# The causal mask of an attention maximum moves from TensorE to VectorE, and raw weights land in the place of their low parts

### What does this kernel compute?

```python
# x: (2, 1024, 1024); layer a has 32 heads of 32, causal, with a gated adapter prefix of 10 rows
x = x + attn_a(layernorm(x), ...)
x = x + ffn(layernorm(x), ...)        # dense + LoRA experts with sparsemax routing
x = x + attn_b(layernorm(x), ...)     # 8 heads of 16, not causal
x = x + ffn(layernorm(x), ...)

# in attn_a, where the change acts
q, k = rope(q), rope(k)
scores = einsum('bhqd,bhkd->bhqk', q, k) / sqrt(32)
scores = where(causal, scores, -inf)
y = einsum('bhqk,bhkd->bhqd', softmax(scores), v)
```

### What does the change do?

The mask matmul of the maximum's pass is left out. In the blocks on the diagonal VectorE runs one tensor_tensor_reduce: it adds a mask of 512 float32 columns (zeros, and the triangle in the last 128) to the scores, writes the sum back over them in PSUM, and accumulates the maximum; the other blocks keep tensor_reduce. To make room in SBUF, the raw weights of each of the three projections land where that projection's low part will be, so a load waits for the last projection that reads the low part, not for the previous conversion; `rot` is halved, so a rope step on VectorE waits for the step before it, not for the one before that.

```diff
-        mask_max = keep("mask_max", [P, P], BF16)
...
-        rot = att("rot", [P, T], F32)
-        over_tables = att.at
-        assert over_tables == over_w
+        assert att.at <= over_w
+        att = Region(over_w)
+        over_tables = att.at
         cos = att("cos", [P, T], F32)
         sin = att("sin", [P, T], F32)
-        wq = [att.split(f"wq{p}", [P, CC, P]) for p in range(3)]
-        wq_raw = att("wq_raw", [P, CC, P], F32)
+        wq, wq_raw = [], []
+        for p in range(3):
+            wq.append(att.split(f"wq{p}", [P, CC, P]))
+            wq_raw.append(Region(att.at - CC * P * 4)(f"wq_raw{p}", [P, CC, P], F32))
+        rot = att("rot", [P, HALF], F32)
+        mask_max = att("mask_max", [P, HALF], F32)
...
-            mm = pe.matmul(bank[:, 0:k1 - k0], qst[0:96, j % 4, qt * P:(qt + 1) * P], kst[0:96, j % 4, k0:k1],
-                           start=True, stop=True)
-            if diag:
-                mm = pe.matmul(bank[:, k1 - k0 - P:k1 - k0], ident16[:], mask_max[:], start=False, stop=True,
-                               skip_group_check=True)
-            mm.then_inc(SA.max_ready, 1)
+            pe.matmul(max_bank(n)[:, 0:k1 - k0], qst[0:96, j % 4, qt * P:(qt + 1) * P], kst[0:96, j % 4, k0:k1],
+                      start=True, stop=True).then_inc(SA.max_ready, 1)
...
-            dve.tensor_reduce(m_part[:, j % 2, col:col + 1], max_bank(n)[:, 0:k1 - k0], AX.X,
-                              ALU.max).then_inc(SA.max_used, 1)
+            scores, to = max_bank(n)[:, 0:k1 - k0], m_part[:, j % 2, col:col + 1]
+            if k1 == (qt + 1) * P:
+                dve.tensor_tensor_reduce(out=scores, in0=scores, in1=mask_max[:, HALF - (k1 - k0):HALF], scale=1.0,
+                                         scalar=LOWEST, op0=ALU.add, op1=ALU.max, accum_out=to).then_inc(SA.max_used, 1)
+            else:
+                dve.tensor_reduce(to, scores, AX.X, ALU.max).then_inc(SA.max_used, 1)
...
-            dve.wait_ge(rope_done, n - 2)
+            dve.wait_ge(rope_done, n - 1)
...
-            if not first:
-                sp.wait_ge(SA.w_lo, n)
-            sp.dma_start(wq_raw[:], w_qkv[g, p]).then_inc(SA.w_in, 16)
+            if g:
+                sp.wait_ge(SA.proj_done, proj_count(g - 1, (Q1, K1, V1)[p]))
+                if p:
+                    sp.wait_ge(akv_mm, 2 * (g - 1) + p)
+            sp.dma_start(wq_raw[p][:], w_qkv[g, p]).then_inc(SA.w_in[p], 16)
...
-            pool.wait_ge(SA.w_in, 16 * n + 16)
-            if not first:
-                pool.wait_ge(SA.proj_done, proj_count(g - 1, (Q1, K1, V1)[p]))
-                if p:
-                    pool.wait_ge(akv_mm, 2 * (g - 1) + p)
+            pool.wait_ge(SA.w_in[p], 16 * g + 16)
```

More of the change, by code:

```diff
@@ L59 @@
 MASKED = -1e30
+LOWEST = -3e38
 SCALE_A = HD ** -0.5
@@ L314, in __init__ @@
                 self.aux = sem(f"{n}aux")
-                self.w_in, self.w_hi, self.w_lo = sem(f"{n}w_in"), sem(f"{n}w_hi"), sem(f"{n}w_lo")
+                self.w_in = [sem(f"{n}w_in{i}") for i in range(3)]
+                self.w_hi, self.w_lo = sem(f"{n}w_hi"), sem(f"{n}w_lo")
                 self.proj_done, self.raw_in = sem(f"{n}proj_done"), sem(f"{n}raw_in")
@@ L470, in sp_start @@
             sp_load_x(sp, x_in.rearrange("(t p) c -> p t c", p=P))
-            sp_a_weights(sp, 0, 0, first=True)
+            sp_a_weights(sp, 0, 0)
             sp.dma_start(at_raw[:], adapter).then_inc(at_in, 16)
@@ L495, in pool_start @@
                                base=0, pattern=[[1, P]], channel_multiplier=-1).then_inc(c_set, 1)
-            pool.affine_select(out=mask_max[:], in_=mask_max[:], compare_op=ALU.is_ge, fill=MASKED,
+            pool.affine_select(out=mask_max[:, HALF - P:HALF], in_=mask_max[:, HALF - P:HALF], compare_op=ALU.is_ge, fill=MASKED,
                                **row_minus_column).then_inc(c_set, 1)
@@ L581, in pe_max @@
             qt, k0, k1, _ = HA.max[i]
-            diag = k1 == (qt + 1) * P
-            bank = max_bank(n)
-            mm = pe.matmul(bank[:, 0:k1 - k0], qst[0:96, j % 4, qt * P:(qt + 1) * P], kst[0:96, j % 4, k0:k1],
-                           start=True, stop=True)
-            if diag:
-                mm = pe.matmul(bank[:, k1 - k0 - P:k1 - k0], ident16[:], mask_max[:], start=False, stop=True,
-                               skip_group_check=True)
-            mm.then_inc(SA.max_ready, 1)
+            pe.matmul(max_bank(n)[:, 0:k1 - k0], qst[0:96, j % 4, qt * P:(qt + 1) * P], kst[0:96, j % 4, k0:k1],
+                      start=True, stop=True).then_inc(SA.max_ready, 1)
         def dve_max(dve, g, v, first=False, last=False):
@@ L610, in dve_max @@
             n = max_index(j, i, first)
-            _, k0, k1, col = HA.max[i]
+            qt, k0, k1, col = HA.max[i]
             dve.wait_ge(SA.max_ready, HA.items * hb + n + 1)
-            dve.tensor_reduce(m_part[:, j % 2, col:col + 1], max_bank(n)[:, 0:k1 - k0], AX.X,
-                              ALU.max).then_inc(SA.max_used, 1)
+            scores, to = max_bank(n)[:, 0:k1 - k0], m_part[:, j % 2, col:col + 1]
[4 more added lines that the diff above has]
+                dve.tensor_reduce(to, scores, AX.X, ALU.max).then_inc(SA.max_used, 1)
             if i == HA.n - 1:
@@ L940, in dve_a_rope @@
             dve.wait_ge(SA.raw_in, n)
-            dve.wait_ge(rope_done, n - 2)
-            dve.stream_shuffle(rot[:, cols], turn[:, cols], [(i + HD // 2) % HD for i in range(HD)]).then_inc(turned, 1)
+            dve.wait_ge(rope_done, n - 1)
+            dve.stream_shuffle(rot[:], turn[:, cols], [(i + HD // 2) % HD for i in range(HD)]).then_inc(turned, 1)
             dve.wait_ge(turned, n)
-            dve.tensor_tensor(rot[:, cols], rot[:, cols], sin[:, cols], ALU.mult).then_inc(sin_done, 1)
+            dve.tensor_tensor(rot[:], rot[:], sin[:, cols], ALU.mult).then_inc(sin_done, 1)
         def first_room(p):
@@ L980, in dve_first_rope @@
                 steps = [(later, p + 1) for later in (turned, cos_done, sin_done, rope_done)]
-            x, x_turned, cols = turn[:, first_room(p)], rot[:, first_room(p)], slice(half * HALF, (half + 1) * HALF)
+            x, x_turned, cols = turn[:, first_room(p)], (rot[:], y[:, 0:HALF])[p], slice(half * HALF, (half + 1) * HALF)
             dve.wait_ge(*copied)
@@ L1004, in pool_a_rope, with sp_a_weights, pool_a_weights @@
             pool.wait_ge(sin_done, n)
-            pool.tensor_tensor(turn[:, cols], turn[:, cols], rot[:, cols], ALU.add).then_inc(rope_done, 1)
+            pool.tensor_tensor(turn[:, cols], turn[:, cols], rot[:], ALU.add).then_inc(rope_done, 1)
             pool.wait_ge(SA.src_hi, n)
             pool.tensor_tensor(src[p][1][:, cols], turn[:, cols], raw(src[p][0][:, cols]), ALU.subtract).then_inc(SA.src_lo, 1)
-        def sp_a_weights(sp, g, p, first=False):
-            n = 3 * g + p
-            if not first:
-                sp.wait_ge(SA.w_lo, n)
-            sp.dma_start(wq_raw[:], w_qkv[g, p]).then_inc(SA.w_in, 16)
+        def sp_a_weights(sp, g, p):
+            if g:
[3 more added lines that the diff above has]
+            sp.dma_start(wq_raw[p][:], w_qkv[g, p]).then_inc(SA.w_in[p], 16)
         def act_a_weights_hi(act, g, p):
-            act.wait_ge(SA.w_in, 16 * (3 * g + p) + 16)
-            act.copy(wq[p][0][:], wq_raw[:]).then_inc(SA.w_hi, 1)
+            act.wait_ge(SA.w_in[p], 16 * g + 16)
+            act.copy(wq[p][0][:], wq_raw[p][:]).then_inc(SA.w_hi, 1)
         def pool_a_weights_lo(pool, g, p):
             pool.wait_ge(SA.w_hi, 3 * g + p + 1)
-            pool.tensor_tensor(wq[p][1][:], wq_raw[:], raw(wq[p][0][:]), ALU.subtract).then_inc(SA.w_lo, 1)
-        def pool_a_weights(pool, g, p, first=False):
-            n = 3 * g + p
-            pool.wait_ge(SA.w_in, 16 * n + 16)
-            if not first:
-                pool.wait_ge(SA.proj_done, proj_count(g - 1, (Q1, K1, V1)[p]))
-                if p:
-                    pool.wait_ge(akv_mm, 2 * (g - 1) + p)
-            pool.tensor_copy(wq[p][0][:], wq_raw[:]).then_inc(SA.w_hi, 1)
-            pool.wait_ge(SA.w_hi, n + 1)
-            pool.tensor_tensor(wq[p][1][:], wq_raw[:], raw(wq[p][0][:]), ALU.subtract).then_inc(SA.w_lo, 1)
+            pool.tensor_tensor(wq[p][1][:], wq_raw[p][:], raw(wq[p][0][:]), ALU.subtract).then_inc(SA.w_lo, 1)
+        def pool_a_weights(pool, g, p):
+            pool.wait_ge(SA.w_in[p], 16 * g + 16)
+            pool.tensor_copy(wq[p][0][:], wq_raw[p][:]).then_inc(SA.w_hi, 1)
+            pool_a_weights_lo(pool, g, p)
         def sp_a_result_denominators(sp, g, last=False):
```

### What does the profiler show before the change?

One profiled execution on the slowest core, in us unless ns is written; L12 is line 12 of the kernel. 1 busy time (PEld: TensorE's weight loads), 2 busy tenths in 40 slices (PEclk: granted clock), 3 DMA queues, 4 the chain that ended last, 5 costly groups with the idle time before them and its releaser, 6 DMA issues.

```text
span 1150.3 us, 15898 instructions; the slowest of 8 cores (1142.2 to 1150.3 us)
## 1 busy us (share of the span) xinstructions
PE 1057.8 (92%) x5560; PEld 798.7 (69%) x5560; DVE 750.8 (65%) x1570; ACT 569.3 (49%) x1175; POOL 308.2 (27%) x189
## 2 busy tenths in 40 slices
PE   2988999999999999999999977789998999998858
PEld 2766677767777777777777745558885888886747
DVE  7754767767767767767777669962575235726752
ACT  3503767666666666666676665681213010216710
POOL 2113343442433524425325102050042000013310
PEclk9989999999999999999999997899998999997979
DMA  7042143243152252333323252428202003115100
GB/s 221 19 101 71 29 107 77 70 109 85 55 134 63 70 122 58 101 94 80 102 68 79 66 118 56 150 83 293 74 1 73 1 1 128 74 49 129 39 1 37
DMA packets 39469, 94.49 MB, mean 82 GB/s; under 512 B 13502, under 2 KB 14558, under 8 KB 39390
## 3 DMA queue, kind: packets, MB, share of 16 engines
q1 hardware_dynamic: 39102, 92.43, 29.4%
q0 software_dynamic: 288, 1.05, 0.3%
HBM read 47.09 MB, written 10.44 MB: 50 GB/s over the span
## 4 chain that ended last, share of the span: by engine, by line
PE 73%; DVE 12%; DMA 5%; SPq 4%; issue 3%; ACT 3%; POOL 2%; ACTq 0%; DVEq 0%; POOLq 0%
PE banks L798 16%; PE banks L1817 14%; PE banks L699 8%; PE banks L584 5%; PE banks L650 5%; PE banks L450 2%; DVE m_part L613 2%; PE banks L2051 2%; PE banks L1807 2%; PE banks L2156 2%; PE banks L1237 2%; DVE prob_lo L678 2%; PE banks L825 2%; PE banks L2125 1%; SPq L636 1%
## 5 line engine op out<-in xcount | busy, mean ns | idle before, releaser
L613 DVE TENSOR_REDUCE m_part<-banks 128x1 f32<-128x512 f32 (+3 forms) x384 | 211.7, 553 | 163.6 <-PE banks L584 80.8
L662 ACT ACTIVATE banks<-banks 128x512 f32<-128x512 f32 (+3 forms) x384 | 184.4, 480 | 160.8 <-PE banks L653 82.4
L678 DVE TENSOR_TENSOR prob_lo<-banks,prob_hi 128x512 fp32r<-128x512 f32 (+3 forms) x384 | 209.6, 546 | 15.3 <-ACT prob_hi L671 14.4
L671 ACT CAST prob_hi<-banks 128x512 fp32r<-128x512 f32 (+3 forms) x384 | 185.1, 482 | 8.3
L584 PE MATMUL banks<-kst,qst 96*128 96x512 f32 (+3 forms) x384 | 154.7, 405 | 6.8 <-DVE m_row_lo L605 2.5
L650 PE MATMUL banks<-qst,kst 98*128 98x512 f32 (+3 forms) x384 | 138.4, 361 | 9.6 <-DVE prob_lo L678 7.4
L798 PE MATMUL banks<-xt_hi,wq_hi 128*128 128x512 f32 x336 | 139.5, 415 | 1.2 <-DVE vst L905 1.2
L699 PE MATMUL banks<-prob_hi,vst 128*66 128x512 f32 (+3 forms) x384 | 134.6, 351 | 5.5 <-ACT y_out L714 4.0
L798 PE MATMUL banks<-xt_hi,wq_lo 128*128 128x512 f32 x336 | 136.3, 406 | 0.0
L798 PE MATMUL banks<-xt_lo,wq_hi 128*128 128x512 f32 x336 | 135.9, 404 | 0.0
L699 PE MATMUL banks<-prob_lo,vst 128*66 128x512 f32 (+3 forms) x384 | 130.9, 341 | 0.0
(11 more groups left out here) (276 smaller groups left out, 1972.9 us busy)
## 6 DMA issues: line engine op xcount, KB each, us to landing
wq_raw<-w_qkv_dram SPq DMA_DIRECT2D x24, 512.0 KB, 4.0
X<-x_in_dram SPq DMA_DIRECT2D x8, 1024.0 KB, 10.2
qst<-srcq_hi SPq DMA_DIRECT2D x64, 128.0 KB, 2.4
kst<-srck_hi SPq DMA_DIRECT2D x64, 128.0 KB, 2.4
w_raw<-w_base_dram SPq DMA_DIRECT2D x12, 512.0 KB, 5.4
qst<-srcq_lo SPq DMA_DIRECT2D x32, 128.0 KB, 2.4
kst<-srck_lo SPq DMA_DIRECT2D x32, 128.0 KB, 2.5
y<-y_out SPq DMA_DIRECT2D x64, 64.0 KB, 2.0
```

The costliest lines, as they stand in the source:

```text
L613: dve.tensor_reduce(m_part[:, j % 2, col:col + 1], max_bank(n)[:, 0:k1 - k0], AX.X, ALU.max).then_inc(SA.max_used, 1)
L662: act.activation(scores, scores, ACT.Exp, scale=SCALE_A).then_inc(SA.exp_done, 1)
L671: act.copy(phl[0][:, u % HA.ring, 0:q1 - q0], main_bank(u)[:, 0:q1 - q0]).then_inc(SA.hi_done, 1)
L678: dve.tensor_tensor(phl[1][:, u % HA.ring, 0:q1 - q0], main_bank(u)[:, 0:q1 - q0], raw(phl[0][:, u % HA.ring, 0:q1 - q0]), ALU.subtract).t ...
```

### What were the times without the change?

| | before |
|---|---|
| time, median of 3 | 1154.26 us (1153.21 to 1220.25) |
| the profiled execution: its time, its span on the slowest core | 1152.12 us, 1150.3 us |
| busy: TensorE / VectorE / ScalarE / GpSimd | 1057.8 / 750.8 / 569.3 / 308.2 us |
| chain that ended last, by engine | PE 73%, DVE 12%, DMA 5%, queue of SyncE 4% |
| L584, score matmul of the maximum's pass | x384, 154.7 us, mean 405 ns |
| L587, mask matmul of the maximum's pass | x256, 230 / 231 / 330 ns (min, median, max), first at 70.8, last at 738.5 us |
| L613, reduction to the maximum (VectorE) | x384, 211.7 us, mean 553 ns |
| loads of raw attention weights | x24, 512 KB, 4.0 us to landing |

### What happened to the run time?

Change in run time: -1.6%.

| | before | after |
|---|---|---|
| time, median | 1154.37 us | 1135.3 us |
| ratio, 95% interval | | 0.9841, 0.9822 to 0.9861 |
| profiled execution: its time, span of the slowest core | 1152.12, 1150.3 us | 1135.25, 1133.5 us |
| busy: TensorE / VectorE / ScalarE / GpSimd | 1057.8 / 750.8 / 569.3 / 308.2 us | 1033.4 / 753.2 / 568.9 / 309.6 us |

The kernel became 1.6% faster, by 18 to 19 us. A ratio goes by the slowest of the eight cores; the mean of their spans in the two profiled executions fell by 16.4 us, from 1146.0 to 1129.7.

The account below looks back on a forecast made before the run. TensorE was taken to bound the seven groups with projections, VectorE the last. From 1154 us, 25 for the masks came off, giving 1129; small terms cancelled, and unshrinking stack waits made it 1130 us, range 1121 to 1148.

Parts of the forecast that it names:

- the mechanism: In seven groups with projections TensorE sets the pace, busy 83.80 of 84 us; 224 mask matmuls leave its path.
- The price of one mask matmul: In TensorE's queue: 0.04 us itself plus 0.09 uncovered weight loading, half for 128-column blocks, 0.11 us on average.
- The forecast sum of 24.6 us for 224 masks: In the seven groups with projections: 224 mask matmuls removed at 0.11 us each, all on the path.
- What was said not to shrink: Between groups: waits for stack transfers do not shrink with TensorE, so 1130 us was said instead of 1129.
- VectorE's share: Maximum's pass on VectorE: no added instruction, fused pass equal or some 60 ns dearer, 2 us a group on 61.
- The way to a slower kernel: Fused pass at twice 690 ns adds some 18 us per group to VectorE, stalling TensorE: about 1165 us; slower 0.06.
- the last group: Group without projections, VectorE busy 41.16 of 42 us: shorter TensorE queue gives nothing, dearer passes could add 1 us.
- The new places of the raw weights: Ahead of the first group: a chain of three loads and conversions goes, giving 1 to 2 us, cancelled by VectorE's cost.

### Why was the prediction right, and what it mis-sized?

The forecast was 1130 us within 1121 to 1148, with a chance of 0.5 for more than 2% and of 0.44 for less than that either way. The kernel took 1135.3 us, 1.6% less than before (ratio 0.9841, 0.9822 to 0.9861). The range held, and the mechanism is the one that was named. That it came within 5 us has some luck in it: the masks gave 3 us less and new waits took 6 us more than was said, and the new places of the weights gave 2.5 to 4 us where nothing was counted.

**The main cause.** 256 mask matmuls left TensorE's queue, and in the seven groups of heads that carry projections TensorE sets the pace. With only the new places of the raw weights and rot, and the mask still on TensorE, the kernel takes 1151.2 us (ratio 0.9966); with the mask on VectorE as well, 1135.3 (0.9841). The quotient of the ratios is 0.9875 (0.985 to 0.990, by adding the two intervals' squares), so moving the mask is worth 14.4 of about 18.4 us. The stretch from the first product with values to the last adapter key matmul of the seventh group says the same in the traces: 532.0 against 517.4 us. The terms below add up to it: 21.5 us for 224 masks, less 5.5 and 1.5 us of waits that came with the shorter queue, is 14.5.

**The price of one mask matmul** was read from the distance of starts: 0.04 us for the mask and 0.09 for the weight load behind it, half of that for blocks of 128 columns, 0.11 in the mean. It measured 0.095 to 0.097. The reading of starts was right where the profile's duration of 0.23 us would have given 50 us and more. The Trainium skill says in "TensorE: Matmul & The Clock Gate", section "Back-to-back issue gap", that the spacing in a stream of loads and matmuls is set by both kinds, pipelined; this trace agrees, since 128 columns of mask took 0.04 us and held up the next matmul by 0.09. The forecast read a slot with a projection behind the mask, 0.13 us for 256 columns and 0.07 for 128; with an adapter key product behind it a block of 384 columns paid only 0.08, and ten of the 48 slots have no projection. The forecast sum of 24.6 us for 224 masks should have been 21.5 by the measured price.

**What was said not to shrink** is the step that was mis-sized most. The forecast took 1 us off the gain for the waits for stack transfers between groups, saying that they do not shrink with TensorE. They grew: in the seven groups with projections from 1.6 us before to 7.3 after. TensorE also began to wait for ScalarE's copy of y (the product with the values) out of PSUM, 1.5 us in sum. The chain behind the first of these is the copy of y, three stores of y and six transfers of the stack (the operands of the next group's first score matmuls) in SyncE's queue at 0.5 to 0.6 us each, and 2.4 us to land. In five of seven groups it used to end just when TensorE came to the stack. Now TensorE comes 0.2 us sooner, the copy of y starts 0.3 us later because a cast ahead of it in ScalarE's queue waits for GpSimd, and an issue of SyncE that takes 0.3 to 1.1 us longer falls into four groups instead of two; why the last, no run shows. Issuing the stack ahead of the stores of y took these waits to 0.0 and the kernel to 1126.8 us (ratio 0.976). With the mask on TensorE the same reordering was worth 3.9 us of that stretch instead of 6.9. So the change and SyncE's order together are worth more than each alone, and the kernel that was measured gives about a quarter of the masks' worth (5.5 of 21.5 us, beside 1.8 us of such waits with the new places alone) back at this wait.

**VectorE's share** was taken as equal or 60 ns dearer for each pass, with no instruction more. It is 7 ns dearer for 512 columns, and there is an instruction more, a 137 ns read of the accumulator, which overlaps the next one. With the mask added on both engines the same stretch took 532.1 us, against 532.0 with the plain reduction; with no mask in the maximum's pass the kernel took 1138.1 us, no less than with it. The way to a slower kernel, the fused pass at twice the time of the reduction, did not come about. Nor did the last group grow: from the last adapter score to the last product with the values it took 104.0 us after, 104.8 before.

**The new places of the raw weights** were said to give 1 to 2 us and to be cancelled by VectorE. They gave 3.9 us (2.6 to 5.2) by the slowest core, 2.5 in the mean of the cores, and nothing cancelled it. About 1.9 us of it is a wait of TensorE near the start, behind a load of weights that could not begin until the ones before were converted; the rest is not explained by any run here.

**Where the masks gave nothing.** Behind the last adapter key matmul, in the seventh group, the kernel takes 508.1 us instead of 508.3, although 35 or so of the 256 masks lay there. Twenty are those of the last group, which the forecast had counted out, rightly. The others, in the remaining slots of the seventh group, it had counted in. Eight or nine of them lay ahead of the last adapter score; that part went from 24.3 to 24.8 us, and a wait of 1.4 us for the stack, absent before, took their gain away. With the stack issued first the part takes 23.2 us.

### What carries over to other kernels?

Price a small instruction on a pipelined engine by the distance of starts around it, and include the weight load that it leaves uncovered. When the pacing engine gets shorter, list the chains that feed it and do not get shorter with it (a queue of issues, a landing time, a cast that waits for another engine) and compare their ends with the new time of need: here five groups of seven had no slack at all. On a queue that issues transfers in order, put the one that the pacing engine waits for ahead of stores that nobody waits for soon.

### What did the runs show of the hardware?

- Weight loads of 128 float32 columns take 189 to 197 ns in this trace, those of a bf16 mask 98. The Trainium skill, in "TensorE: Matmul & The Clock Gate", section "LDWEIGHTS (loading the stationary operand)", gives columns / 1.2 ns, by which both would be estimated at 107 ns; the float32 loads measure nearly twice that, and the measurement decides. Here are the two kinds, in the kernel after, 200 to 580 us:

```profile
L801 PEld LDWEIGHTS banks<-xt_hi,wq_hi 128*128 128x128 f32 x225 | 42.8, 190 | 8.3 <-issue 1.7
...
L656 PEld LDWEIGHTS banks<-mask_main,ident 128*128 128x128 bf16 x151 | 14.8, 98 | 18.3 <-issue 14.1
```

- A fused add and maximum over a bank of PSUM, with the sum written back to PSUM, takes as long as the maximum alone: 697 against 690 ns for 512 columns, and 0.35 against 0.34 us from its start to the next pass for 256.
- Reading the accumulator, 137 ns by the profile, starts together with the next VectorE instruction and costs no time that these runs can show.
- An issue of a store of y or of a stack transfer holds SyncE's queue for 0.5 to 0.6 us, and a transfer of 128 KB between places in SBUF lands 2.4 us after its issue. In some groups one issue takes up to 1.6 us; no run shows why.
